# Four state-space drives of the last token group made by TensorE instead of VectorE

## The edit

For steps 56 to 59 the drive is no longer a VectorE multiplication. TensorE makes B of group 7 with tokens on the partitions, and turns dx of group 7 into rows; ScalarE copies both to SBUF and writes, for each of these steps, four 128x128 diagonal matrices (the identity scaled by a column of B). TensorE multiplies the dx rows by the diagonals into a whole bank for each step, and the scan reads its drive there; its decay goes to SBUF. The DMA of these four steps spreads only C. The delta and dx of group 7 are made before the scan of step 53 rather than after that of step 55, and in group 7 each scan is put ahead of the next drive. On TensorE the sums of steps 52 to 55 stand behind the new matmuls. Three step counters now share a semaphore with others.

```diff
+LAST_FIRST = NSTEP - NH
+DIAG_BANK = {LAST_FIRST: 2, LAST_FIRST + 1: 4, LAST_FIRST + 2: 3, LAST_FIRST + 3: 5}
...
         def drive_of(j):
+            if j in DIAG_BANK:
+                return bank[DIAG_BANK[j]][:]
...
+        def decay_of(j):
+
+            return drive_late[:, j % RS, :] if j in DIAG_BANK else bank[DECAY[j % 2]][:]
...
+                if j in DIAG_BANK:
+
+                    sp.dma_start(bc_of(j)[:, 1:2], src[1:2].partition_broadcast(P)).then_inc(done, 16)
+                else:
+                    sp.dma_start(bc_of(j), src.partition_broadcast(P)).then_inc(done, 16)
...
+            for k in range(GT):
+                ins = pe.matmul(bank[0][:, G + k * NS:G + (k + 1) * NS], tile_T(NT - GT + k), W_BC[:, 0:NS],
+                                start=True, stop=True)
+            ins.then_inc(rows_filled, 1)
+
+            def dx_turn():
+                pe.wait_ge(rows_copied, 1)
+                pe.wait_ge(dx_ready, NG)
+                turn_rows(bank[0], lambda k: dx_of(NG - 1)[:, k * P:(k + 1) * P], rows_filled)
+
+            def diag_drive(j):
+
+                n = j - LAST_FIRST
+                pe.wait_ge(rows_copied, 2)
+                pe.wait_ge(diag_ready, n + 1)
+                for k in range(GT):
+                    for u in range(2):
+                        ins = pe.matmul(bank[DIAG_BANK[j]][:, u * G + k * P:u * G + (k + 1) * P], dx_rows[:, k, :],
+                                        diag_B[:, n, u, k, :], start=True, stop=True)
+                ins.then_inc(drive_pe, 1)
...
             for j in range(EARLY, first):
                 state_sum(j)
+                n = j - EARLY
+                if n == 3:
+                    dx_turn()
+                    diag_drive(first)
+                    diag_drive(first + 1)
+                    diag_drive(first + 2)
+                elif n == 5:
+                    diag_drive(first + 3)
+
+            pe.wait_ge(scan_done, 2 * (first + 1) + 2)
             y_parts(NG - 2)
...
+            def diagonals(j):
+                n = j - LAST_FIRST
+                act.wait_ge(rows_copied, 1)
+                for u in range(2):
+                    for k in range(GT):
+                        ins = act.activation(diag_B[:, n, u, k, :], ident[:], ACT.Copy,
+                                             scale=B_rows[:, k, 2 * n + u:2 * n + u + 1])
+                ins.then_inc(diag_ready, 1)
...
-            for j in late[4:]:
-                behind_scan(j)
-            decay_step(NH * (NG - 1))
-            decay_step(NH * (NG - 1) + 1)
+            behind_scan(late[4])
+            act.wait_ge(rows_filled, 1)
+            act.activation(B_rows[:], bank[0][:, G:G + GT * NS].rearrange("p (k n) -> p k n", k=GT), ACT.Copy)\
+               .then_inc(rows_copied, 1)
+            diagonals(LAST_FIRST)
+            behind_scan(late[5])
+            diagonals(LAST_FIRST + 1)
+            diagonals(LAST_FIRST + 2)
+            act.wait_ge(rows_filled, 2)
+            act.activation(dx_rows, bank[0][:, 0:G].rearrange("p (k d) -> p k d", k=GT), ACT.Copy).then_inc(rows_copied, 1)
+            decay_step(LAST_FIRST)
+            behind_scan(late[6])
+            decay_step(LAST_FIRST + 1)
+            behind_scan(late[7])
+            decay_step(LAST_FIRST + 2)
+            diagonals(LAST_FIRST + 3)
+            decay_step(LAST_FIRST + 3)
...
+                if i == 5:
+
+                    delta_sum(NG - 1)
+                    dve.wait_ge(delta_ready, NG)
+                    dve.tensor_tensor(dx_of(NG - 1), delta_of(NG - 1), group_T(NG - 1), ALU.mult).then_inc(dx_ready, 1)
                 scan_step(late[i])
-            delta_sum(NG - 1)
-            dve.wait_ge(delta_ready, NG)
-            dve.tensor_tensor(dx_of(NG - 1), delta_of(NG - 1), group_T(NG - 1), ALU.mult).then_inc(dx_ready, 1)
-            drive_step((NG - 1) * NH)
             for j in range((NG - 1) * NH, NSTEP):
                 n = j % NH
-                if j + 1 < NSTEP:
+                scan_step(j)
+                if j + 1 < NSTEP and j + 1 not in DIAG_BANK:
                     drive_step(j + 1)
-                scan_step(j)
```

More of the change, by code:

```diff
@@ L248, in sandwich @@
         soft = sb("soft", [P, G])
+        B_rows = sb("B_rows", [P, GT, NS])
         y_sum = sb("y_sum", [P, W])
@@ L291, in sandwich @@
                                         for _ in range(3)]
+        diag_B = part(RS * 2 * GT * P, weights).rearrange("p (j u k t) -> p j u k t", j=RS, u=2, k=GT)
+        dx_rows = part(GT * P, weights).rearrange("p (k d) -> p k d", k=GT)
         at[0] = 0
@@ L433, in sandwich @@
         acc_done = sem("acc_done")
-        moe_step = sem("moe_step")
         expA_ready = sem("expA_ready")
@@ L448, in sandwich @@
         decay_ready = sem("decay_ready")
-        drive_pool, drive_dve = sem("drive_pool"), sem("drive_dve")
+        drive_pool, drive_dve, drive_pe = sem("drive_pool"), sem("drive_dve"), sem("drive_pe")
+        rows_filled, rows_copied, diag_ready = sem("rows_filled"), sem("rows_copied"), sem("diag_ready")
         scan_done = sem("scan_done")
@@ L459, in sandwich @@
         ctx_ready = sem("ctx_ready")
-        fold_step, fold_rows_ready, fold_filled = sem("fold_step"), sem("fold_rows_ready"), sem("fold_filled")
+        fold_rows_ready, fold_filled = sem("fold_rows_ready"), sem("fold_filled")
         tail_step = sem("tail_step")
@@ L513, in wait_drive @@
         def wait_drive(eng, j):
-            if j < DRIVE_POOL:
+            if j in DIAG_BANK:
+                eng.wait_ge(drive_pe, j - LAST_FIRST + 1)
+            elif j < DRIVE_POOL:
                 eng.wait_ge(drive_pool, j + 1)
             else:
-                eng.wait_ge(drive_dve, j - DRIVE_POOL + 1)
+                eng.wait_ge(drive_dve, j - DRIVE_POOL + 1 - (len(DIAG_BANK) if j > LAST_FIRST else 0))
         def wait_bc(eng, j):
@@ L586, in spread @@
                 done = bc_in[j % RING_A] if j < EARLY else bc_late_in[(j - EARLY) % RING_B]
-                sp.dma_start(bc_of(j), src.partition_broadcast(P)).then_inc(done, 16)
+                if j in DIAG_BANK:
+                    sp.dma_start(bc_of(j)[:, 1:2], src[1:2].partition_broadcast(P)).then_inc(done, 16)
+                else:
+                    sp.dma_start(bc_of(j), src.partition_broadcast(P)).then_inc(done, 16)
             for s in range(NT):
@@ L1316, in decay_step @@
                 act.wait_ge(delta_ready, g + 1)
-                if j >= 2:
+                if j in DIAG_BANK:
+                    act.wait_ge(scan_done, 2 * (j - RS) + 2)
+                elif j >= 2:
                     act.wait_ge(scan_done, 2 * j - 2)
                 for u in range(2):
-                    ins = act.activation(bank[DECAY[j % 2]][:, u * G:(u + 1) * G], delta_of(g), ACT.Exp,
+                    ins = act.activation(decay_of(j)[:, u * G:(u + 1) * G], delta_of(g), ACT.Exp,
                                          scale=negA[:, 2 * n + u:2 * n + u + 1])
@@ L1327, in behind_scan @@
                 act.wait_ge(scan_done, 2 * j + 2)
-                if n + 2 < NH:
+                if n + 2 < NH and j + 2 not in DIAG_BANK:
                     decay_step(j + 2)
@@ L1518, in _ @@
                 behind_scan(j)
+            def diagonals(j):
[6 more added lines that the diff above has]
+                ins.then_inc(diag_ready, 1)
             scan_input(NG - 1)
-            for j in late[2:3]:
-                behind_scan(j)
+            behind_scan(late[2])
             bc_copy(NG - 1)
-            for j in late[3:4]:
-                behind_scan(j)
+            behind_scan(late[3])
             softplus_terms(NG - 1)
-            for j in late[4:]:
-                behind_scan(j)
-            decay_step(NH * (NG - 1))
-            decay_step(NH * (NG - 1) + 1)
+            behind_scan(late[4])
[15 more added lines that the diff above has]
+            decay_step(LAST_FIRST + 3)
             def y_out(g):
@@ L1688, in scan_step @@
                 for u in range(2):
-                    dve.tensor_tensor_scan(pair(hs_of(j))[:, u], bank[DECAY[j % 2]][:, u * G:(u + 1) * G],
+                    dve.tensor_tensor_scan(pair(hs_of(j))[:, u], decay_of(j)[:, u * G:(u + 1) * G],
                                            pair(drive_of(j))[:, u], state[:, 2 * n + u:2 * n + u + 1],
@@ L1700, in _ @@
             centre_steps = Steps(dve, centre_step)
-            fold = Steps(dve, fold_step)
+            fold = n_steps
             def fold_norm():
@@ L1739, in _ @@
             moe_rows = [moe_out[:, k, :] for k in range(GT)]
-            m_steps = Steps(dve, moe_step)
+            m_steps = y_steps
             def group_start(g):
```

## The computation

```python
delta = jax.nn.softplus(x @ W_delta)
B_sel, C_sel = x @ W_B, x @ W_C
A = -jnp.exp(A_log)
def step(h, inp):
    d_t, x_t, b_t, c_t = inp
    decay = jnp.exp(d_t[:, :, None] * A)
    h = h * decay + (d_t * x_t)[:, :, None] * b_t[:, None, :]
    y = jnp.einsum('bdn,bn->bd', h, c_t)
    return (h, y)
...
ssm_out = _layernorm(ssm_out, ln_gamma, ln_beta)
context = ssm_out @ W_ctx * context_scale
```

## The kernel as it stood

| | before |
|---|---|
| median of three runs | 693.53 us (692.37 to 694.59) |
| profiled execution | 696.84 us, span 695.0 us |
| PE busy | 639.9 us (92%) |
| DVE busy | 505.6 us (73%) |
| ACT busy | 342.7 us (49%) |
| POOL busy | 323.0 us (46%) |
| scans of VectorE, line 1689 | 735 ns each |
| decays of ScalarE, line 1320 | 470 ns each |
| products with C of GpSimd, line 704 | 1284 ns each |

### Profiler output for the unedited kernel

How to read it: one execution, slowest core, us unless ns; L and a number is a source line. 1 busy time by engine, 2 the same in 40 slices (tenths; PEclk the granted TensorE clock), 3 DMA queues, 4 the chain that set the end, 5 groups by cost and what they waited for, 6 DMA issues and landing times. The chain is left out here.

```text
span 695.0 us, 18183 instructions
## 1 busy us (share of the span) xinstructions
PE 639.9 (92%) x7064; PEld 572.5 (82%) x7064; DVE 505.6 (73%) x1385; ACT 342.7 (49%) x787; POOL 323.0 (46%) x327
## 2 busy tenths in 40 slices
PE   4999999999999999999999999999997785678995
PEld 4899899899889988998899899989996783566773
DVE  6668776277647875787578667865787699976787
ACT  2434535563646375637563756375634426424452
POOL 2043201260397138713871387138615554653763
PEclk9999999999999999999999999999999896779998
DMA  9500000341044104410440055005501600602001
GB/s 307 161 10 10 17 1 17 94 108 32 9 133 112 28 2 140 109 31 5 136 118 21 11 131 118 22 15 127 126 14 31 231 15 23 222 1 62 1 31 31
DMA packets 35145, 48.87 MB, mean 70 GB/s; under 512 B 3826, under 2 KB 16756, under 8 KB 34676
## 3 DMA queue, kind: packets, MB, share of 16 engines
q1 hardware_dynamic: 35060, 47.71, 24.6%
HBM read 42.20 MB, written 1.31 MB: 63 GB/s over the span
## 5 line engine op out<-in xcount | busy, mean ns | idle before, releaser
L1376 ACT ACTIVATE arena<-bank 128x512 f32<-128x512 f32 x222 | 122.6, 595 | 82.3 <-PE bank L927 32.8
L1478 ACT ACTIVATE arena<-bank 128x256 f32<-128x256 f32 x160 | 61.3, 383 | 126.5 <-PE bank L1148 126.5
L1146 PE MATMUL bank<-arena_r,weights_r 128*128 128x256 f32 x320 | 98.6, 308 | 4.8 <-DVE arena L1860 2.8
L1891 DVE TENSOR_TENSOR arena<-bank,mask 128x512 f32<-128x512 f32 x128 | 79.4, 682 | 22.5 <-PE bank L950 19.2
L1860 DVE TENSOR_TENSOR arena<-bank,arena 128x256 f32<-128x256 f32 x160 | 65.9, 422 | 39.4 <-ACT arena L1478 37.4
L1148 PE MATMUL bank<-arena_r,weights_r 128*128 128x256 f32 x320 | 91.4, 286 | 0.0
L1147 PE MATMUL bank<-arena_r,weights_r 128*128 128x256 f32 x320 | 91.3, 285 | 0.0
L1092 PE MATMUL bank<-w2T,arena 128*128 128x128 f32 x640 | 85.2, 276 | 0.1
L1092 PEld LDWEIGHTS bank<-w2T,arena 128*128 128x128 f32 x640 | 78.5, 192 | 0.8 <-DVE arena L1860 0.5
L1689 DVE TENSOR_TENSOR_SCAN hs<-bank,state,drive 128x256 f32<-128x256 f32 x96 | 66.5, 735 | 10.4 <-ACT bank L1320 7.8
L687 POOL TENSOR_TENSOR drive<-dx,bc_ring 128x512 f32<-128x512 f32 x48 | 61.3, 1278 | 14.9 <-DMA bc_ring<-bc_rows 14.4
(11 more groups left out here) (238 smaller groups left out, 1404.2 us busy)
## 6 DMA issues: line engine op xcount, KB each, us to landing
bc_ring<-bc_rows SPq DMA_DIRECT2D x48, 512.0 KB, 5.0
arena<-bc_rows SPq DMA_DIRECT2D x16, 512.0 KB, 10.1
arena<-arena SPq DMA_DIRECT2D x32, 128.0 KB, 5.0
x<-x_dram SPq DMA_DIRECT2D x4, 256.0 KB, 7.7
weights<-w1T_dram SPq DMA_DIRECT2D x1, 1024.0 KB, 5.9
weights<-w3T_dram SPq DMA_DIRECT2D x1, 1024.0 KB, 8.1
w2T<-w2T_dram SPq DMA_DIRECT2D x1, 1024.0 KB, 10.4
arena<-W_dram SPq DMA_DIRECT2D x4, 256.0 KB, 2.9
```

The costliest lines, as they stand in the source:

```text
L1146: pe.matmul(ab, w_hi[:, e, part_m], xg_hi, start=True, stop=False)
L1376: act.activation(dst, bank[bank_of(job)][:], ACT.Copy).then_inc(drained[bank_of(job)], 1)
L1478: act.activation(sil[:, m, :], bank[2 * m][:, 0:G], ACT.Silu).then_inc(sil_ready, 1)
L1891: dve.tensor_tensor(dst, bank[bank_of(job)][:], mask[:], ALU.mult)\
```

## Timing with the edit

The edit hardly moved the run time (-0.29%).

| | before | after |
|---|---|---|
| median of 22 runs each, same chips | 694.61 us (692.02 to 696.58) | 692.27 us (689.34 to 695.36) |
| ratio | 1 | 0.9971, 95% interval 0.9960 to 0.9982 |
| profiled execution | 696.84 us, span 695.0 us | 693.55 us, span 691.8 us |
| DVE busy | 505.6 us | 501.7 us |
| ACT busy | 342.7 us | 347.3 us |

The kernel became 2.34 us faster by the medians; the ratio puts it at 0.29%, with an interval that does not hold 1. Both profiled executions lie above their medians, before by 2.2 us and after by 1.3, so the stage is compared by times counted from one event in each trace: the start of the scan of step 48, at 577.07 us before and 576.63 after. The profiled execution before, 696.84 us, is longer than every one of its 22 timed ones (692.02 to 696.58), so its trace may not be typical.

A forecast was written before the change was run, and what follows sets the result against it. It took the chain of late scan steps as the bound from 577 to 618 us; last scan 1 to 2.5 us earlier, clock 0 to 2, less possible waits, sum about 2 us less: 691.6 us, 689.3 to 694.3 at 8 in 10.

The forecast's parts named there:

- the first scan would come no earlier than before: Start of group 7 on VectorE: first scan at 597.5 to 598.5 us, since ScalarE hands over dx rows at about 596.
- the diagonal: ScalarE's added work: sixteen diagonals at up to 0.43 us each, near 1.5 us a step, three steps ahead of the first drive.
- the last scan: End of VectorE's scans in group 7: four scans with only a pause for the fourth drive, ending 1 to 2.5 us earlier.
- The counted 4.7 us off VectorE: Late scans on VectorE: drives 56 to 59 and the waits for B leave it, about 4.7 us.
- the wait of 0.76 us: VectorE's late scans: one of two waits for B that the change was to take off, 0.76 us.
- The wait of 0.35 us: VectorE's late scans: the other wait for B that the change was to take off, 0.35 us.
- the 1.54 us of one drive: VectorE's drives 56 to 59, all to be taken off: 0.69 us each, but one of 1.54 us.
- a held clock in the last sums: TensorE's last three sums, 5.49 us: a backlog should hold its clock higher, worth another 0 to 2 us.
- TensorE as the new limit: TensorE idles at the first diagonal product, turns cold, 1.83 us for each of fourteen sums and products; kernel about 696 us.
- VectorE's wait for the turned y of group 6: Sums of steps 52 to 55 and turned y of group 6 come 7 us later; VectorE may wait for them.

## Afterwards

### Why the prediction was right on the time and wrong in several of its steps

**The time.** The forecast was 691.6 us, about 2 us less than the 693.53 of the first three runs, by taking four drives off VectorE's chain of late scans. Measured were 692.27 against 694.61 us, 2.34 us less, ratio 0.9971 (0.9960 to 0.9982). In the two traces the stretch from the start of the scan of step 48 to the end of the last TensorE sum shrank from 40.90 to 38.46 us, and the rest after it stayed at about 77 us. That the total came out so near is in part luck: 1.17 us came ahead of the first scan of the last group, where nothing was forecast, less came between its scans than was counted, and the trace before is of an execution longer than all 22 timed ones.

**The main cause** is that TensorE makes the four drives, with what this needs: the decays of those steps in SBUF and the old sums behind the new matmuls, which no run separates from the drives. No kernel without these drives showed a gain clear of noise. The kernel before with delta and dx of the last group made before the scan of step 53 had a ratio of 1.0013; with each scan put ahead of the next drive as well, 0.9999; and with filler matmuls instead, which held TensorE's clock at 1.00 from 600 to 608 us, 0.9993. The 95% intervals of these three all hold 1. The kernels with the drives had 0.9971 as changed, 0.9966 with full B and C transfers put back, 0.9979 with the sum of step 52 moved ahead of the new drives, and 0.9961 with the drives of steps 60 to 63 made one step ahead again, and none of their intervals holds 1. Counted from the start of the scan of step 48, their last scan ended after 34.27 to 34.99 us; without TensorE's drives it ended after 35.89 to 36.83. TensorE's drives without the earlier dx and the new order were not run.

**How it gains.** VectorE alone has two ways, and both lose. With each drive one step ahead, the first scan of group 7 (steps 56 to 63) stands behind the drive of step 57, whose row comes late: the scan starts at 20.16 us before, and at 20.60 with dx early, after a pause of 1.34 us. The trace names no releaser for that pause; in the kernel before (0.76 us) and in the one with filler matmuls (1.45 us) it names the DMA of the rows at this place. With the scan put ahead of the next drive it starts at 19.08, but each scan then follows its own drive and the steps are 2.06 us apart instead of 1.88. With drives from TensorE the first scan starts at 18.99 and the next two follow with no drive between them, three pairs in 3.94 us.

**Wrong: the first scan would come no earlier than before.** The prediction put it at 597.5 to 598.5 us of the trace, against 597.23 before, because ScalarE would hand over the dx rows at about 596. It started at 595.62, which is 1.17 us earlier once both traces are counted from the same event, and the rows were out at 594.31. The term that was mis-sized is the diagonal: priced at up to 0.43 us each from the row of another operation, it took 0.30 to 0.32, so the twelve diagonals ahead of the first drive took 3.7 us instead of up to 5.2.

**Right on the last scan, for another reason.** It was forecast 1 to 2.5 us earlier and came 2.29 earlier, 1.85 from the common event. Of this, 1.17 us lie ahead of the first scan. Within group 7, where the forecast expected the gain, only 0.68 us came: 16.67 us from the first scan's start to the last scan's end before, 15.99 after. The counted 4.7 us off VectorE were too much for this stretch. The drives of steps 56 and 57 and the wait of 0.76 us, 2.1 us of it, stand ahead of the first scan. The wait of 0.35 us, for which the trace names no releaser, and the 1.54 us of one drive are not in the two kernels that keep the old order: 15.35 us with dx early and 15.36 with filler matmuls. The change itself loses time there too: 0.47 us of pause for the drive of step 59, 1.43 us for the drive of step 60 against 0.67 for others, 0.32 us for the decay of step 60, and 0.17 and 0.19 us at steps 62 and 63, whose scans stand right behind their own drives. With the old order for the last four drives the stretch took 15.27 us.

**Not borne out in the trace: a held clock in the last sums.** Up to 2 us were counted for it. TensorE's clock was indeed 1.00 from 600 to 608 us, where it had been 0.70 and 0.50, but it fell to 0.63 from 612 to 616, after waits of 1.84 and 0.93 us for GpSimd's products, and the last two sums took 1.9 us each. From last scan to last sum 3.48 us passed, against 4.07 before and 3.13 to 3.56 in the three other kernels without TensorE's drives. With full B and C transfers and the same sums the clock stayed at 1.00 and 2.52 us passed. Whether some timed executions gained by the clock is open. Of the 22 of the changed kernel, the eight with a mean clock of 0.981 or more took 690.7 us on average, the other fourteen 693.4. Of 58 executions of the kernel before that were timed beside the experiments none was above 0.978, and they took 694.4 on average. The mean clock is of the whole program, so it does not say in which stretch it was higher, and the kernel with filler matmuls had 0.976 to 0.983 with no gain.

**Did not happen: TensorE as the new limit.** The danger that it turns cold at its first diagonal product did not come true: the first 24 records took 2.94 us, 0.245 us a matmul, at a clock of 1.00, though TensorE had waited 1.29 us. VectorE's wait for the turned y of group 6, which was feared too, is not in the trace.

**Open.** How much of the 2.34 us belongs to VectorE's shorter chain and how much to TensorE's clock is not separated. How much would be added by undoing the new order for the last drives (0.71 us earlier last scan in the trace) or by moving the old sum ahead (0.58 us) is not settled by the timed runs, whose intervals overlap that of the change.

### What to carry to other kernels

Where an engine alternates between a chain and the making of its inputs, look at the inputs that stand ahead of the chain and at those between its links. An early first scan alone (19.08 us) brought no time, since a drive then stood ahead of every further scan; with four drives off the engine both places became shorter. A schedule change and an offload should be tried apart as well as together: here the schedule alone brought 0.9999. Put work that follows its own input one step ahead wherever its operands are there; with every scan right behind its own drive the steps were 2.06 us apart instead of 1.88. Do not take one trace for the time: two kernels ended this stage 1.54 and 1.82 us earlier than the trace before, and their timed runs showed no gain.

### What the runs showed of the hardware

- A scan (128x256 float32) reads its drive from PSUM and its decay from SBUF at the same price as the other way round: a median of 723 ns for 8 scans of the changed kernel, against 722 ns for 24 scans of the kernel before.
- A multiplication of two SBUF operands on VectorE that meets a GpSimd product under way ends after it: dx took 1.33 us from 586.45 in the kernel before with dx made earlier and each scan ahead of the next drive, where the trace has a GpSimd product from 586.23 to 587.49, and 0.43 us after the change, where GpSimd was idle until 589.50. The scans, with one operand in PSUM, did not: a pair that started at 600.02 in the changed kernel, with a product under way from 599.54 to 600.80, took 1.39 us as it did elsewhere. The Trainium skill, page "SBUF — State Buffer", section "SBUF: two separate sides", says that the port pair shared by VectorE and GpSimd is held exclusively for a whole instruction, and that VectorE contends with two SBUF inputs, against a GpSimd operation that reads SBUF; these rows agree.
- A scan right behind its own drive starts about 0.09 us after that drive has ended (594.59 and 0.67 us, then 595.35, with all drives on VectorE and each scan ahead of the next drive), where a scan behind another step's drive starts about 0.09 us before it ends (597.00 and 0.67, then 597.58, with each drive one step ahead). This is the difference of 2.06 and 1.88 us a step.
